# Attention kernel: the last transposes, the value products and the projections moved one pair of steps later

### Which function is being tuned?

```python
q = (x @ Wq).reshape(B, L, H, DH)
k = (x @ Wk).reshape(B, L, KV, DH)
v = (x @ Wv).reshape(B, L, KV, DH)
...
q = q * cos + _rotate_half(q) * sin
k = k * cos + _rotate_half(k) * sin
qg = q.reshape(B, L, KV, G, DH)
scale = DH ** (-0.5)
attn = jnp.einsum('bqkgd,bskd->bkgqs', qg, k) * scale
attn = jax.nn.softmax(attn, axis=-1)
out = jnp.einsum('bkgqs,bskd->bqkgd', attn, v).reshape(B, L, H * DH)
return out @ Wo
```

### Which lines change?

The last two transposes of an iteration move to step 1 of the next one. The eight value groups run after steps 3, 5, ... 17, and the jobs after steps 19, 21, 23 and 25, where 25 is step 1 of the next iteration. The value jobs of a batch move from the iteration g = 3 of the batch before to g = 0 of their own. The second half of the input statistics moves from g = 3 to g = 0 of the next batch, and GpSimd's normalisation to the head of g = 1. SyncE moves the values ahead of the next batch's keys for g = 3, and the denominators ahead of the values for g = 0.

```diff
-    JOBS = [Q_JOBS, Q_JOBS + N_JOBS, Q_JOBS + K_JOBS, Q_JOBS + V_JOBS]
-    FIRST = N_JOBS + K_JOBS + Q_JOBS + V_JOBS + Q_JOBS
+    JOBS = [V_JOBS + Q_JOBS, Q_JOBS + N_JOBS, Q_JOBS + K_JOBS, Q_JOBS]
+    FIRST = N_JOBS + K_JOBS + Q_JOBS + Q_JOBS
...
-    JOB_AT = {0: [], 4: [17, 21, 23, 23], 7: [17, 19, 19, 21, 21, 23, 23], 8: [17, 17, 19, 19, 21, 21, 23, 23]}
+    JOB_AT = {0: [], 4: [19, 21, 23, 25], 7: [19, 19, 21, 21, 23, 23, 25], 8: [19, 19, 21, 21, 23, 23, 25, 25]}
...
-    GROUP_AT = {2 * n + 1: n for n in range(NJ // GROUP)}
-    TURN_AT = {s: [s - 3, s - 2] for s in range(3, STEPS, 2)}
-    TURN_AT[STEPS - 1] += [STEPS - 2, STEPS - 1]
-    O_AT = {16: (0, 1), 17: (2, 3)}
-    INV_AT = 17
-    STATS_AT = [(KV - 2, 17), (KV - 2, 19), (KV - 2, 21), (KV - 1, 17), (KV - 1, 19), (KV - 1, 21)]
+    GROUP_AT = {2 * n + 3: n for n in range(NJ // GROUP)}
+    O_AT = {18: (0, 1), 19: (2, 3)}
+    INV_AT = 19
+    STATS_AT = [(KV - 2, 19), (KV - 2, 21), (KV - 2, 23), (KV, 19), (KV, 21), (KV, 23)]
...
                 def move_v(b, g):
                     pause(sp, pv_done, (b * KV + g) * NJ)
-                    hold(sp, x_out, FIRST_AT["q1"] if b == 0 else job_no(b, 0, 0))
+                    hold(sp, x_out, job_no(b, 0, len(V_JOBS)))
...
                     if not last_it(i):
                         move_q((g + 1) % 2, i + 1)
-                        if g == KV - 1:
-                            hold(sp, part["k"], b * (2 * LINKS) + 4 * LINKS)
-                            move_k(0, 0)
-                    move_v(b, g)
+                    if g > 0:
+                        move_v(b, g)
+                    if g == KV - 1 and not last_it(i):
+                        hold(sp, part["k"], b * (2 * LINKS) + 4 * LINKS)
+                        move_k(0, 0)
                     if not first_it(i):
                         move_inv(i - 1)
+                    if g == 0:
+                        move_v(b, g)
+                    if not first_it(i):
                         store(i - 1)
...
+                    if not last_batch(b) and g == 1:
+                        normalise(b + 1)
                     if not last_it(i):
                         for c in range(2):
                             rotate(pool, "q", c, i * 2 + (2 + c), scratch, jobs_before(b, g, 2 * c + 2), (q_in[g % 2], (b * 2 + (g // 2 + 1)) * (Q_MOVES * 16)))
...
-                    if not last_batch(b) and g == (0 if b else 1):
-                        normalise(b + 1)
...
                     for s in range(STEPS):
                         maxima(i, s)
-                        for n in TURN_AT.get(s, ()):
-                            turn(i, par, n)
+                        if s % 2 and s > 1:
+                            for n in (s - 3, s - 2):
+                                turn(i, par, n)
+                        elif s % 2 and not first_it(i):
+                            for n in (STEPS - 2, STEPS - 1):
+                                turn(i - 1, 1 - par, n)
```

More of the change, by code:

```diff
@@ L317, in attention @@
     V_JOBS = [("v", n, 0) for n in range(TT // 2)]
-    JOBS = [Q_JOBS, Q_JOBS + N_JOBS, Q_JOBS + K_JOBS, Q_JOBS + V_JOBS]
-    FIRST = N_JOBS + K_JOBS + Q_JOBS + V_JOBS + Q_JOBS
-    FIRST_AT = {"n": 0, "k": 3, "q": 7, "v": 11, "q1": 14}
+    JOBS = [V_JOBS + Q_JOBS, Q_JOBS + N_JOBS, Q_JOBS + K_JOBS, Q_JOBS]
+    Q_AT = [len(V_JOBS), 0, 0, 0]
+    FIRST = N_JOBS + K_JOBS + Q_JOBS + Q_JOBS
+    FIRST_AT = {"n": 0, "k": 3, "q": 7, "q1": 11}
     PER_BATCH = sum(len(u) for u in JOBS)
-    JOB_AT = {0: [], 4: [17, 21, 23, 23], 7: [17, 19, 19, 21, 21, 23, 23], 8: [17, 17, 19, 19, 21, 21, 23, 23]}
+    JOB_AT = {0: [], 4: [19, 21, 23, 25], 7: [19, 19, 21, 21, 23, 23, 25], 8: [19, 19, 21, 21, 23, 23, 25, 25]}
     GROUP = 3
-    GROUP_AT = {2 * n + 1: n for n in range(NJ // GROUP)}
-    TURN_AT = {s: [s - 3, s - 2] for s in range(3, STEPS, 2)}
-    TURN_AT[STEPS - 1] += [STEPS - 2, STEPS - 1]
-    O_AT = {16: (0, 1), 17: (2, 3)}
-    INV_AT = 17
-    STATS_AT = [(KV - 2, 17), (KV - 2, 19), (KV - 2, 21), (KV - 1, 17), (KV - 1, 19), (KV - 1, 21)]
+    GROUP_AT = {2 * n + 3: n for n in range(NJ // GROUP)}
+    O_AT = {18: (0, 1), 19: (2, 3)}
+    INV_AT = 19
+    STATS_AT = [(KV - 2, 19), (KV - 2, 21), (KV - 2, 23), (KV, 19), (KV, 21), (KV, 23)]
     STATS_1_AT = [(0, 17), (0, 17), (0, 19), (0, 19), (0, 21), (0, 21)]
@@ L391, in jobs @@
             if last_batch(b):
-                return Q_JOBS if g < KV - 2 else []
+                return (JOBS[0], Q_JOBS, [], [])[g]
             return JOBS[g]
         def job_no(b, g, n):
-            before = min(g, KV - 2) * len(Q_JOBS) if last_batch(b) else sum(len(u) for u in JOBS[:g])
+            before = sum(len(jobs(b, x)) for x in range(g))
             return b * PER_BATCH + (len(FIRST) + before + n)
@@ L402, in jobs_before @@
             if g > 0:
-                return job_no(b, g - 1, n)
-            return job_no(b - 1, KV - 1, n) if b else FIRST_AT["q1"] + n
+                return job_no(b, g - 1, Q_AT[g - 1] + n)
+            return job_no(b - 1, KV - 1, Q_AT[KV - 1] + n) if b else FIRST_AT["q1"] + n
         def jobs_at(b, g, s):
-            rows = jobs(b, g)
-            return [(n, rows[n]) for n in range(len(rows)) if JOB_AT[len(rows)][n] == s]
+            found = []
+            for late in (STEPS, 0):
+                bb, gg = divmod(b * KV + g - (late > 0), KV)
+                if bb >= 0:
+                    rows = jobs(bb, gg)
+                    found += [(bb, gg, n, rows[n]) for n in range(len(rows)) if JOB_AT[len(rows)][n] == s + late]
+            return found
         def stats_at(b, g, s):
@@ L413, in stats_at @@
                 return [(1, n) for n, at in enumerate(STATS_1_AT) if at == (g, s)]
-            return [(b + 2, n) for n, at in enumerate(STATS_AT) if at == (g, s) and b + 2 < NB]
+            found = [(b + 2, n) for n, at in enumerate(STATS_AT) if at == (g, s)]
+            found += [(b + 1, n) for n, at in enumerate(STATS_AT) if at == (KV + g, s) and b > 0]
+            return [(c, n) for c, n in found if c < NB]
         def where(s):
@@ L580, in iteration @@
                             group(b, g, GROUP_AT[s])
[L581 to L584, removed]
+                        for bb, gg, n, (job, c, h) in jobs_at(b, g, s):
+                            if n < NQ and (bb or gg):
+                                pe.wait_ge(o_out, (bb * KV + gg) * NQ + (n + 1 - NQ))
+                            pe.wait_ge(x_out, job_no(bb, gg, n - NQ + 1))
                             if (job, c) == ("n", 0):
-                                pe.wait_ge(norm_ready, b + 2)
-                            project(O[:, n % NQ], job, c, h, xT, (g + 2) % KV)
+                                pe.wait_ge(norm_ready, bb + 2)
+                            project(O[:, n % NQ], job, c, h, xT, (gg + 2) % KV)
                 def drain():
@@ L631, in copies @@
                 def copies(b, g, s):
-                    i = b * KV + g
-                    for n, (job, c, h) in jobs_at(b, g, s):
-                        free = None
+                    for bb, gg, n, (job, c, h) in jobs_at(b, g, s):
+                        i, free = bb * KV + gg, None
                         if job == "q" and h == 0:
@@ L637, in copies @@
                         if job == "k" and h == 0:
[L638 to L641, removed]
+                            free = part["k"], bb * (2 * LINKS) + (c + 1) * LINKS
+                        if (job, c) == ("v", 0) and bb:
+                            free = v_in, i * (V_MOVES * 16)
+                        evacuate(O[:, n % NQ], job_no(bb, gg, n), job, c, h, free)
                 def iteration(b, g):
@@ L765, in drain @@
                 def drain():
+                    for n in (STEPS - 2, STEPS - 1):
+                        turn(NIT - 1, 1, n)
                     invert(NIT - 1, 1)
```

### Where does the old version spend its time?

One profiled execution on the slowest core, in us unless ns is written; L12 is line 12 of the kernel. 1 busy time (PEld: TensorE's weight loads), 2 busy tenths in 40 slices (PEclk: granted clock), 3 DMA queues, 4 the chain that ended last, 5 costly groups with the idle time before them and its releaser, 6 DMA issues. The chain is left out here.

```text
span 2548.9 us, 58052 instructions
## 1 busy us (share of the span) xinstructions
PE 2151.1 (84%) x20292; PEld 1188.1 (47%) x20293; DVE 1840.0 (72%) x3303; ACT 1005.4 (39%) x2156; POOL 878.8 (34%) x764
## 2 busy tenths in 40 slices
PE   0457999999999999999999989858996699899892
PEld 0432444444444444444444443327885365555551
DVE  8429999999989999989999979942546244444441
ACT  2024655655555655555556545530111121111110
POOL 0042245254254254263363352210444233333331
PEclk6579999999999999999999999988998799999996
DMA  2122333433333333323333333337885333333334
GB/s 46 41 64 65 88 83 92 107 93 84 100 94 87 105 87 93 103 82 97 98 87 96 86 84 96 93 92 205 275 283 184 76 57 54 54 54 51 54 54 118
DMA packets 211319, 246.14 MB, mean 97 GB/s; under 512 B 55713, under 2 KB 180129, under 8 KB 210977
## 3 DMA queue, kind: packets, MB, share of 16 engines
q1 hardware_dynamic: 178848, 204.01, 30.3%
q0 software_dynamic: 19584, 26.62, 5.2%
q10 hardware_dynamic: 12672, 12.58, 1.5%
HBM read 99.53 MB, written 68.06 MB: 66 GB/s over the span
## 5 line engine op out<-in xcount | busy, mean ns | idle before, releaser
L621 ACT ACTIVATE a_prob<-ps_s,a_nmax 128x768 f32<-128x768 f32 x768 | 686.1, 898 | 625.4 <-DVE a_nmax L740 625.4
L740 DVE TENSOR_REDUCE a_nmax<-ps_s 128x1 f32<-128x768 f32 x768 | 697.1, 948 | 99.3 <-PE ps_s L553 88.6
L746 DVE STREAM_TRANSPOSE a_probT<-a_prob 128x768 f32<-128x768 f32 x768 | 698.7, 950 | 15.2 <-ACT a_prob L621 15.2
L553 PE MATMUL ps_s<-a_kT,a_qT 64*128 64x384 f32 x3072 | 627.2, 522 | 91.6 <-ACT a_prob L621 79.2
L560 PE MATMUL ps_o<-a_probT,a_vrep 32*64 32x384 f32 x12288 | 563.3, 492 | 30.3 <-DVE a_probT L746 30.1
L553 PEld LDWEIGHTS ps_s<-a_kT,a_qT 64*128 64x128 f32 x3072 | 260.8, 188 | 435.9 <-ACT a_prob L621 300.1
L682 POOL TENSOR_TENSOR a_o<-a_o,a_invrow 128x1536 f32<-128x1536 f32 x32 | 110.4, 3451 | 878.3 <-DMA a_invrow<-inv_d 864.9
L560 PEld LDWEIGHTS ps_o<-a_probT,a_vrep 32*64 32x64 f32 x12288 | 244.8, 132 | 322.2 <-issue 131.2
L440 POOL TENSOR_TENSOR a_prod<-a_raw,a_table 128x384 f32<-128x384 f32 x312 | 303.1, 1004 | 58.0 <-ACT a_raw L613 54.4
L1266 POOL DMA_INDIRECT acc_d<-e_y,e_row_i x104 | 161.4, 1552 | 370.7 <-DMA acc_d<-e_y,e_row_i 331.4
L1206 PE MATMUL ps_eh<-ew,e_xT 128*128 x416 | 206.0, 618 | 27.3 <-issue 15.9
(11 more groups left out here) (202 smaller groups left out, 1459.2 us busy)
## 6 DMA issues: line engine op xcount, KB each, us to landing
a_qT<-a_qp SPq DMA_DIRECT2D x512, 96.0 KB, 2.2
a_vrep<-a_vraw SPq DMA_DIRECT2D x512, 48.0 KB, 2.0
a_invrow<-inv_d SPq DMA_DIRECT2D x64, 384.0 KB, 5.0
oT_d<-a_o SPq DMA_DIRECT2D x32, 768.0 KB, 3.6
r_oT<-oT_d SPq DMA_DIRECT2D x192, 128.0 KB, 3.5
e_x<-xs_d SPq DMA_DIRECT2D x104, 132.0 KB, 2.4
ew<-in_L_ffn_W_dram SPq DMA_DIRECT2D x16, 512.0 KB, 7.0
a_kT<-a_kp SPq DMA_DIRECT2D x128, 48.0 KB, 2.3
```

Source lines behind the costliest of these rows:

```text
L553: last = pe.matmul(S[:, s % 2, r, 0:HALF], qT[rows, par, 2 * hp + c, P * t:P * t + P], kT[rows, par, :], start=True, stop=True)
L621: act.activation(prob[:, s % RING, :].rearrange("p (r k) -> p r k", r=2), S[:, s % 2, :, 0:HALF], ACT.Exp, bias=nmax[:, s % RING:s % RING ...
L740: v.tensor_reduce(nmax[:, s % RING:s % RING + 1], S[:, s % 2, :, 0:HALF], AX.XY, ALU.max, negate=True).then_inc(max_ready, 1)
L746: v.transpose(turned(par, s), prob[:, s % RING, :]).then_inc(t_ready, 1)
```

### How fast was the old version?

| what | before |
|---|---|
| median of three runs | 2553.55 us (2553.18 to 2561.96) |
| the profiled execution, its own time | 2551.1 us |
| its span in the trace | 2548.9 us |
| PE busy, 400 to 1400 us | 188 to 192 us in each 200 us |
| DVE busy, same stretch | 186 to 190 us in each 200 us |
| granted clock, same stretch | 0.97 to 1.00 of full |
| first value group of g = 0, 1, 2, 3, 0, 1, 2 starts at | 753.63, 799.69, 845.11, 892.30, 940.56, 985.05, 1030.47 us |
| two steps without value products or more than one job, by DVE (reductions at 976.30 and 979.75 us) | 3.45 us |
| two steps with two query jobs, by PE (jobs at 874.01 and 878.28 us) | 4.27 us |

### What did the forecast say?

PE or DVE, whichever is fuller, bounds each pair of steps. Stalls of 6.3 us less 3.9 us gain make a batch 2.4 us longer, say 1.9, over 8 batches 15 us: 2568 us, range 2535 to 2592.

### What happened to the run time?

Slower: a run takes 0.99% more time than it did.

The changed kernel takes 2582.14 us (median of 9 runs, 2574.21 to 2587.59) against 2555.78 us for the kernel before in the same rounds: a ratio of 1.0099, with a 95% interval of 1.0086 to 1.0113. It is slower by about 25 us. The profiled executions have spans of 2578.1 and 2548.9 us, 29.2 us apart. The last run of value products ends at 1733.75 us (1716.27 + 17.48) instead of 1704.69 us (1687.56 + 17.13), which is 29.1 us later. So the whole difference arises in attention.

What follows compares the result with a forecast made beforehand.

Steps and rivals of the forecast that it cites:

- the size of the stall for the keys: At step 0 after g = 3: keys land at about 47.5 us, wanted at about 44.2, a 3.3 us stall.
- The stall for the values of g = 0: In g = 0, values projected after step 21 land late; the first group comes about 3 us too early.
- The gain of the even load: In attention, g = 3 loses its value jobs; with the burst gone too, a batch takes 3.9 us less.
- the missing burst: Four transposes at an iteration's end, for which PE waits 1.50 us ahead of its first group, are removed.
- The base: In attention, a batch of the kernel before takes 185.4 us (845.11 to 1030.47).
- what the old order of SyncE's moves cost elsewhere: In SyncE's queue: taken off the 2.4 us by which a batch gets longer, leaving say 1.9 us.

### Why was the prediction right in direction and too small?

Attention runs in iterations g = 0 to 3 for each batch. In each, PE makes eight groups of value products, and SyncE's queue carries sixteen query moves, sixteen value moves and four key moves; the value moves may start when the last group has ended. The change put the key moves of the next batch behind the value moves of g = 3. The prediction had the kernel about 15 us longer; it is about 25 us longer.

**The main cause.** The kernel is slower because the keys of the next batch land about 8 us after they are needed: PE waits for them 55.2 us in seven batches, where it never did before. With these four key moves issued by GpSimd instead of SyncE, and nothing else changed, the time falls from 2582.14 to 2546.67 us, to 0.9964 times the kernel before (0.9949 to 0.9979); no wait of PE for keys is left, and only 1.7 us of its weight loads.

**The step that failed: the size of the stall for the keys.** The prediction said that the value moves of g = 3 start when the last value group ends, 33.2 us into the iteration, and that the keys, behind them, miss step 0 by 3.3 us. The group did end there (934.93 us, 33.2 us after the first scores of g = 3 at 901.70). But the value moves began 37.0 us into the iteration, since the sixteen query moves held the queue until 938.59 us. The stall was 7.9 us a batch (55.2 / 7), not 3.3. At the place shown it was 7.64 us: 3.8 us came from the late start, and 0.9 us from PE running out of work after 43.3 us and not 44.2.

Why the queue was late: SyncE's moves of values and denominators, GpSimd's scaling and rotation, and the query moves follow one another around a ring, each starting when the one before is done or has landed, and value moves started 46.8 and 46.9 us apart in the changed kernel (845.05, 891.85, 938.75 us). That is longer than its iterations g = 1 and g = 2 of 45.0 and 46.0 us. So the value moves start 0.2, 2.9 and 3.8 us after the last group of g = 1, 2 and 3, and the last of these delays meets the keys. The trace of the kernel before held the same ring, 45.7 and 45.8 us long (value moves at 783.92, 829.58 and 875.42 us). The prediction priced each transfer from its own first condition, and left out the queue ahead of it. One sum of it is also short of a name: start, sixteen moves and landing (33.2 + 10.0 + 2.3) give 45.5 us and not 47.5; the four key moves, which it does not price, held the queue for 2.43 us.

**A second term that was missing: the clock after the stall.** The windows of the kernel after, ahead of the wait and behind it (start and end, length, busy time and instructions of each engine, granted clock, DMA share, GB/s):

```profile
920.00:944.00 24.00, 23.27 (x274) 10.21 (x259) 23.74 (x29) 14.22 (x32) 18.90 (x20) 1.00 0.34 82
...
952.67:955.60 2.93, 2.93 (x9) 1.25 (x9) 0.96 (x1) 0.24 (x1) 0.00 (x0) 0.50 0.03 4
955.60:958.40 2.80, 2.80 (x6) 1.12 (x6) 2.70 (x3) 1.74 (x4) 0.00 (x0) 0.50 1.01 259
958.40:975.00 16.60, 16.60 (x249) 7.75 (x256) 15.35 (x18) 8.07 (x18) 14.45 (x13) 0.99 0.19 65
```

After a stand of 7.64 us the granted clock is 0.50, which is the 1.2 GHz level of the two, and from 958.40 us on it is 0.99, the 2.4 GHz level. The scores and the query job between take 2.93 us each instead of 1.56. The scores take 2.93 us behind each of the seven waits; the query job takes less in most batches. The Trainium skill, "TensorE: Matmul & The Clock Gate", Part 1, says that an idle array drops to 1.2 GHz and that activity lifts it to 2.4 GHz; the rows here agree. The prediction had no such term. Its price is less than the two pieces of work suggest, since waits behind them shrink: from the first scores of a batch to the next value group PE takes 6.9 us on average, against 5.7 us with the keys issued by GpSimd, of which 0.6 us is a wait for values. So the clock costs 1.2 to 1.7 us a batch.

Together they explain g = 3, which was forecast at 46.9 us: on average PE works 37.6 us from its first group, waits 7.9 us, and takes 6.9 us to the next group, 52.3 us in all. Without the stall, with the keys issued by GpSimd, g = 3 took 43.5 us where the prediction had 43.6.

**The stall for the values of g = 0: right in size, but hidden.** The prediction gave g = 0 a stall of 3 us for late values and 49.8 us in all; it took 49.5 us. The trace after showed another cause at that place, a small VectorE operation held 3.08 us by GpSimd's scaling. With that operation moved away g = 0 still took 49.3 us, PE now waiting 2.7 to 3.6 us for the values. So the late values alone make the iteration that long. The block alone would too, as far as the trace shows: behind it PE came from its scores straight to the group at 816.12 us, so earlier values could not have started that group earlier. With the keys issued by GpSimd no such operation was held, PE waited 4.1 to 5.3 us for the values, and g = 0 took 51.1 us. When GpSimd also took a quarter of these value moves, and the statistics ran earlier, it took 48.5 us.

**The gain of the even load: right, as far as the runs show.** The prediction saw 3.9 us a batch from the missing burst and from g = 3 without value jobs, 181.5 us without stalls. With the keys repaired and most of the lateness of the values gone, a batch takes 183.6 us, some waits for values still in it, and the kernel 2521.89 us, 0.9874 times the kernel before (0.9848 to 0.9899). So the schedule is a good one, and the transfers behind it undo it.

**The base: one batch is not the mean.** The prediction took 185.4 us for a batch of the kernel before, from one batch in the trace. The mean of seven is 188.0 us, because g = 3 varied from 47.3 to 55.0 us with ScalarE's waits for the value moves (35.8 us in seven batches; 0.4 us in the shortest g = 3 and 10.6 us in the longest). The change removes that wait, a gain that the prediction named only as "what the old order of SyncE's moves cost elsewhere", 0.5 us a batch. This error worked against the first one: the forecast sum of 187.8 us for the new batch lies at the old mean, and the real one is 192.8 us. Of the 5.0 us by which the new batch was forecast too short, 2.6 us cancel against the old batch. That 2568 us missed 2582 us by no more is in part luck.

### What carries over to other kernels?

When work moves later in a pipelined loop, ask of each transfer behind it both when its data are ready and when its queue is free, and add the whole ring of queue, engine and queue once around; if that is longer than an iteration, the transfers fall further behind in each one. A queue with idle time right where the data are made (here GpSimd's, after it had rotated the keys) can carry the few urgent moves. And when one delay is found at a place, look for the next that it hides, before its removal is counted as a gain.

### What did the runs show of the hardware?

A VectorE operation on two SBUF operands, six elements in each partition, took 2.83 to 3.14 us in six batches of the changed kernel, instead of 0.12 to 0.17, each time inside a GpSimd operation of 3.4 us over two SBUF operands. With the keys moved ahead of the values again, an operation with a single SBUF operand (TENSOR_SCALAR, 128x6) was held in the same way, 3.32 us. Reductions from PSUM and 32 x 32 transposes beside the same GpSimd operation kept their 1.82 us a pair. The Trainium skill, "SBUF — State Buffer", in "Who interferes with whom", says that a VectorE instruction with two SBUF inputs contends with a GpSimd instruction that reads SBUF, and that the lock is exclusive; the rows of the operation with two operands agree with it.

Four key moves occupied SyncE's queue for 2.43 us and GpSimd's for 2.04 us, about 0.5 to 0.6 us a move in either. The sixteen value moves of 48 KB took 10 to 11 us of the queue, while a move lands 2.0 us after its issue. One store of the output, 768 KB and so as many bytes as the sixteen together, occupied the same queue for 0.36 to 0.53 us. Here the number of moves sets the time of the queue, and not their bytes.
